# Making the high and low parts of q and k together, with DMA placing them for the scores

### Which function is being tuned?

```python
xf = x.reshape(B, C, N)                               # 8, 256, 1024
v = jnp.einsum('oc,bcn->bno', Wv, xf)
q = jnp.einsum('ic,bcn->bni', Wq, xf)                 # i: 64
k = jnp.einsum('ic,bcn->bin', Wk, xf)
relation = jnp.einsum('bni,bim->bnm', q, k) / dist
relation = jax.nn.softmax(relation, axis=-1)
y = jnp.einsum('bnm,bmo->bno', relation, v)
u = jnp.einsum('oc,bchw->bohw', Wu, y)                # then batch norm over the batch, + x, relu
# second layer: group norm, qkv, attention, projection, residual, for each image
```

### What was edited?

For each half, ScalarE copies q and k out of PSUM in one operation on 128 partitions to `q_hi`, and VectorE subtracts in one operation on 128 partitions to `q_lo`. That leaves k's parts on partitions 64 to 127 of the two buffers. For images 1 to 7 two DMA transfers per image then move k's high and low part to the lower and upper partitions of `k_parts`, and one step later two transfers copy q's high and low part from the lower to the upper partitions. The scores multiply the stationary [q high; q high] and then [q low; q low] with the moving [k high; k low]. For image 0 ScalarE and VectorE move both halves of k and double the first half of q; DMA doubles q's second half, and the transfers for that stand on SyncE's queue ahead of the loads of x for image 1.

```diff
-QK_LO_TAKEN = {key: step + (1 if key == (1, 1) else 2) for key, step in QK.items()}
-K_DOUBLED = {b: qk_step(b) + (2 if b == 1 else 3) for b in range(1, B)}
+QK_LO_TAKEN = {key: step + (1 if key[0] == 1 else 2) for key, step in QK.items()}
+K_MOVED = {b: qk_step(b) + (2 if b == 1 else 3) for b in range(1, B)}
+Q_DOUBLED = {b: step + 1 for b, step in K_MOVED.items()}
...
-        qs = sb("qs", [P, 2, N], F32R)
         kt = sb("kt", [P, 4, N], F32R)
+        k_parts, q_hi = kt[:, 0:2, :], kt[:, 2:4, :]
+        q_lo = sb("q_lo", [P, 2, N], F32R)
...
-            def double_k(b):
-
-                sp.wait_ge(k_lo_done, 2 * b + 2)
-                slots = slice(2 * (b % 2), 2 * (b % 2) + 2)
-                sp.dma_start(kt[0:INTER, slots, :].bitcast(F32), kt[INTER:P, slots, :].bitcast(F32))\
-                    .then_inc(k_twice, 16)
+            def move_k(b):
+
+                sp.wait_ge(qk_lo_done, 2 * b + 2)
+                for part, source in enumerate((q_hi, q_lo)):
+                    sp.dma_start(k_parts[part * INTER:(part + 1) * INTER, b % 2, :].bitcast(F32),
+                                 source[INTER:P, b % 2, :].bitcast(F32)).then_inc(k_moved, 16)
+
+            def double_q(b):
+
+                sp.wait_ge(k_moved, 32 * b)
+                for q in (q_hi, q_lo):
+                    sp.dma_start(q[INTER:P, b % 2, :].bitcast(F32),
+                                 q[0:INTER, b % 2, :].bitcast(F32)).then_inc(q_twice, 16)
+
+            def double_rest_of_q0():
+
+                sp.wait_ge(k0_hi_moved, 2)
+                sp.wait_ge(k0_lo_moved, 2)
+                for q in (q_hi, q_lo):
+                    sp.dma_start(q[INTER:P, 0, half(1)].bitcast(F32),
+                                 q[0:INTER, 0, half(1)].bitcast(F32)).then_inc(q0_rest_twice, 16)
...
+            double_rest_of_q0()
             for h in range(2):
                 load_x(1, h)
...
-                for b in at_step(K_DOUBLED, g):
-                    double_k(b)
+                for b in at_step(K_MOVED, g):
+                    move_k(b)
+                for b in at_step(Q_DOUBLED, g):
+                    double_q(b)
...
             def scores_0(n):
                 b, t = divmod(n, NT)
-                if b == 0 and t % (NT // 2) == 0:
-                    pe.wait_ge(q_lo_done, t // (NT // 2) + 1)
-                elif t == 0:
-                    pe.wait_ge(q_lo_done, 2 * b + 2)
-                    pe.wait_ge(k_twice, 16 * b)
+                if n == 0:
+                    pe.wait_ge(q0_hi_twice, 1)
+                    pe.wait_ge(q0_lo_twice, 1)
+                elif n == NT // 2:
+                    pe.wait_ge(q0_rest_twice, 32)
+                elif b > 0 and t == 0:
+                    pe.wait_ge(q_twice, 32 * b)
...
                     if n == 0:
-                        pe.wait_ge((k0_hi_twice, k0_lo_twice)[part], h + 1)
-                    last = mm(s_ps[n % 2][:, h, :], qs[:, b % 2, rows(t)],
-                              kt[:, 2 * (b % 2) + part, half(h)], part == 0, part == 1)
+                        pe.wait_ge(k0_hi_moved, h + 1)
+                        pe.wait_ge(k0_lo_moved, h + 1)
+                    last = mm(s_ps[n % 2][:, h, :], (q_hi, q_lo)[part][:, b % 2, rows(t)],
+                              k_parts[:, b % 2, half(h)], part == 0, part == 1)
...
-            def take_k(b, h):
+            def take_qk(b, h):
                 act.wait_ge(qk_proj, 2 * b + h + 1)
-                copy(kt[INTER:P, 2 * (b % 2), half(h)], m_ps[INTER:P, h, :]).then_inc(k_hi_done, 1)
-
-            def take_q(b, h):
-                copy(qs[0:INTER, b % 2, half(h)], m_ps[0:INTER, h, :]).then_inc(q_hi_done, 1)
+                copy(q_hi[:, b % 2, half(h)], m_ps[:, h, :]).then_inc(qk_hi_done, 1)
...
-            take_k(0, 0)
-            take_q(0, 0)
-            double_k0(0, 0)
-            double_k0(1, 0)
-            take_k(0, 1)
-            double_k0(0, 1)
-            double_k0(1, 1)
-            take_q(0, 1)
+            take_qk(0, 0)
+            move_k0_hi(0)
+            act.wait_ge(k0_hi_moved, 1)
+            act.wait_ge(qk_lo_done, 1)
+            copy(q_hi[INTER:P, 0, half(0)], q_hi[0:INTER, 0, half(0)].bitcast(F32))\
+                .then_inc(q0_hi_twice, 1)
+            take_qk(0, 1)
+            move_k0_hi(1)
...
-            def take_k_lo(b, h):
-                dve.wait_ge(k_hi_done, 2 * b + h + 1)
-                less_hi(kt[INTER:P, 2 * (b % 2) + 1, half(h)], m_ps[INTER:P, h, :],
-                        kt[INTER:P, 2 * (b % 2), half(h)]).then_inc(k_lo_done, 1)
-
-            def take_q_lo(b, h):
-                dve.wait_ge(q_hi_done, 2 * b + h + 1)
-                less_hi(qs[INTER:P, b % 2, half(h)], m_ps[0:INTER, h, :],
-                        qs[0:INTER, b % 2, half(h)]).then_inc(q_lo_done, 1)
+            def take_qk_lo(b, h):
+                dve.wait_ge(qk_hi_done, 2 * b + h + 1)
+                less_hi(q_lo[:, b % 2, half(h)], m_ps[:, h, :], q_hi[:, b % 2, half(h)])\
+                    .then_inc(qk_lo_done, 1)
+
+            def move_k0_lo(h):
+
+                dve.wait_ge(qk_lo_done, h + 1)
+                nc.vector.tensor_copy(k_parts[INTER:P, 0, half(h)],
+                                      q_lo[INTER:P, 0, half(h)].bitcast(F32)).then_inc(k0_lo_moved, 1)
...
-            take_k_lo(0, 0)
-            take_q_lo(0, 0)
+            take_qk_lo(0, 0)
+            move_k0_lo(0)
+            dve.wait_ge(k0_lo_moved, 1)
+            nc.vector.tensor_copy(q_lo[INTER:P, 0, half(0)], q_lo[0:INTER, 0, half(0)].bitcast(F32))\
+                .then_inc(q0_lo_twice, 1)
             dve.wait_ge(shift_ps, 1)
             nc.vector.tensor_copy(shift[:, :], a_ps[:, 0, 0:C]).then_inc(shift_ready, 1)
-            take_k_lo(0, 1)
+            take_qk_lo(0, 1)
+            move_k0_lo(1)
             for g in range(TILES + A_LAG + 1):
                 if g < TILES:
                     scale_scores(g)
-                if g == 0:
-                    take_q_lo(0, 1)
```

More of the change, by code:

```diff
@@ L202, in attention_blocks @@
         tok0_loaded = sem("tok0_loaded")
-        k_hi_done, k_lo_done, k0_hi_twice, k0_lo_twice, k_twice, q_hi_done, q_lo_done = (
-            sem(s) for s in ("k_hi_done", "k_lo_done", "k0_hi_twice", "k0_lo_twice", "k_twice",
-                             "q_hi_done", "q_lo_done"))
+        qk_hi_done, qk_lo_done, k_moved, q_twice = (
+            sem(s) for s in ("qk_hi_done", "qk_lo_done", "k_moved", "q_twice"))
+        k0_hi_moved, k0_lo_moved, q0_hi_twice, q0_lo_twice, q0_rest_twice = (
+            sem(s) for s in ("k0_hi_moved", "k0_lo_moved", "q0_hi_twice", "q0_lo_twice",
+                             "q0_rest_twice"))
         mean_set, shift_ps, shift_ready, tok_shifted, v_hi_done, v_lo_done = (
@@ L379, in project_qk @@
                 if b >= 1:
-                    pe.wait_ge(q_lo_done, 2 * b + h - 1)
+                    pe.wait_ge(qk_lo_done, 2 * b + h - 1)
                 pe.wait_ge(x_loaded[h], 16 * (b + 1))
@@ L442, in gram_tile @@
                 if j == 0:
-                    pe.wait_ge(q_lo_done, 2 * min(b + 3, B))
+                    pe.wait_ge(qk_lo_done, 2 * min(b + 3, B))
                     if b == 0:
@@ L734, in exponentials, with move_k0_hi @@
                     .then_inc(exps[0], 1)
[L736 to L740, removed]
-            take_k(0, 0)
-            take_q(0, 0)
-            double_k0(0, 0)
-            double_k0(1, 0)
-            take_k(0, 1)
-            double_k0(0, 1)
-            double_k0(1, 1)
-            take_q(0, 1)
+            def move_k0_hi(h):
+                act.wait_ge(qk_hi_done, h + 1)
+                copy(k_parts[0:INTER, 0, half(h)], q_hi[INTER:P, 0, half(h)].bitcast(F32))\
+                    .then_inc(k0_hi_moved, 1)
+            take_qk(0, 0)
[6 more added lines that the diff above has]
+            move_k0_hi(1)
             for h in range(2):
@@ L777, in _ @@
                 for b, h in at_step(QK_TAKEN, g):
-                    take_k(b, h)
-                    take_q(b, h)
+                    take_qk(b, h)
                 for b, pair in at_step(V_SPLIT, g):
@@ L978, in _ @@
                 for b, h in at_step(QK_LO_TAKEN, g):
-                    take_k_lo(b, h)
-                    take_q_lo(b, h)
+                    take_qk_lo(b, h)
                 for i in at_step(Z_TAKEN_DVE, g):
```

### Where does the old version spend its time?

One profiled execution on the slowest core, in us unless ns is written; L12 is line 12 of the kernel. 1 busy time (PEld: TensorE's weight loads), 2 busy tenths in 40 slices (PEclk: granted clock), 3 DMA queues, 4 the chain that ended last, 5 costly groups with the idle time before them and its releaser, 6 DMA issues.

```text
span 411.9 us, 7363 instructions; the slowest of 8 cores (408.9 to 411.9 us)
## 1 busy us (share of the span) xinstructions
PE 393.0 (95%) x2660; PEld 352.7 (86%) x2660; DVE 331.9 (81%) x530; ACT 269.9 (66%) x454; POOL 246.5 (60%) x143
## 2 busy tenths in 40 slices
PE   7677998999999999999999999999999999999996
PEld 5346888988997999899889979999999987888896
DVE  0499989888988999698989978979975258687973
ACT  1676887777678768667886877578866335435551
POOL 0655789787788769776968886678755210012320
PEclk9999999999999999999999999999999999999999
DMA  6849869757854885587478646856664000033442
GB/s 177 298 103 246 239 153 269 190 130 200 219 152 111 248 223 133 123 247 204 111 203 214 180 102 155 207 116 139 169 190 103 0 2 0 2 66 92 101 127 76
DMA packets 49907, 62.03 MB, mean 151 GB/s; under 512 B 5520, under 2 KB 45072, under 8 KB 49424
## 3 DMA queue, kind: packets, MB, share of 16 engines
q1 hardware_dynamic: 48880, 60.78, 56.4%
q10 hardware_dynamic: 992, 0.79, 0.8%
HBM read 19.60 MB, written 1.05 MB: 50 GB/s over the span
## 4 chain that ended last, share of the span: by engine, by line
PE 71%; DVE 18%; DMA 4%; issue 3%; ACT 2%; SPq 0%; POOL 0%; ACTq 0%; DVEq 0%
PE a_ps L368 41%; PE m_ps L368 15%; PE s_ps L368 14%; DVE turned L902 7%; DVE pexp L881 3%; DMA tok<-x_tok_dram 3%; DVE pt_lo L910 2%; DVE neg_max L1100 2%; DMA pt<-turned 1%; PE s_ps L503 1%; DVE kt L868 1%; ACT pexp L810 1%; DVE qs L868 1%; SPq L280 0%; DVE kt L1087 0%
## 5 line engine op out<-in xcount | busy, mean ns | idle before, releaser
L1165 POOL TENSOR_TENSOR pt_lo<-pt,pt_hi 128x1024 fp32r<-128x1024 f32 (+2 forms) x50 | 114.1, 2282 | 91.6 <-ACT pt_hi L682 91.3
L902 DVE STREAM_TRANSPOSE turned<-pexp 128x1024 f32<-128x1024 f32 x71 | 147.1, 2071 | 2.4 <-ACT pexp L810 2.4
L368 PE MATMUL a_ps<-v,pt_hi 128*128 128x256 f32 x752 | 137.6, 283 | 3.7 <-POOL pt_lo L1165 2.9
L368 PEld LDWEIGHTS a_ps<-v,pt_hi 128*128 128x128 f32 x752 | 118.2, 190 | 8.2 <-POOL pt_lo L1165 4.2
L368 PE MATMUL a_ps<-v,pt_lo 128*128 128x256 f32 x376 | 106.2, 282 | 0.0
L732 ACT ACTIVATE pexp<-pexp,neg_max 128x1024 f32<-128x1024 f32 x64 | 73.6, 1150 | 38.5 <-DVE neg_max L886 38.4
L881 DVE CUSTOM_DVE_ANT_0 pexp<-s_ps,fixed 128x1024 f32<-128x1024 f32 x64 | 78.0, 1219 | 15.3 <-PE s_ps L368 15.2
L368 PE MATMUL s_ps<-kt,qs 128*128 128x512 f32 x256 | 76.6, 420 | 2.5 <-DVE row_max L881 1.4
L682 ACT ACTIVATE pt_hi<-pt 128x1024 fp32r<-128x1024 f32 (+4 forms) x57 | 53.3, 946 | 30.9 <-DMA pt<-turned 30.3
L368 PEld LDWEIGHTS a_ps<-v,pt_lo 128*128 128x128 f32 x376 | 71.6, 191 | 0.0
L1165 POOL TENSOR_TENSOR in_lo<-pt,in_hi 128x1024 fp32r<-128x1024 f32 x21 | 50.6, 2408 | 22.4 <-ACT in_hi L682 22.4
(11 more groups left out here) (129 smaller groups left out, 470.0 us busy)
## 6 DMA issues: line engine op xcount, KB each, us to landing
pt<-turned SPq DMA_DIRECT2D x280, 128.0 KB, 2.7
x_raw<-x_dram SPq DMA_DIRECT2D x16, 512.0 KB, 4.8
tok<-x_tok_dram SPq DMA_DIRECT2D x15, 512.0 KB, 6.2
kt<-kt SPq DMA_DIRECT2D x7, 512.0 KB, 5.0
tok<-qkv_w_dram SPq DMA_DIRECT2D x1, 768.0 KB, 5.2
out_dram<-u SPq DMA_DIRECT2D x3, 256.0 KB, 2.1
fixed<-consts_dram SPq DMA_DIRECT2D x1, 576.0 KB, 14.0
fixed<-consts_dram SPq DMA_DIRECT2D x1, 512.0 KB, 12.9
```

The source lines that it names most:

```text
L368: return nc.tensor.matmul(o, a, b, start=start, stop=stop)
L902: nc.vector.transpose(turned_32[:, slot, :, :, :].rearrange("p q a c -> p a q c"), pexp[:, n % 2, :].rearrange("p (a r q) -> p a q r", a=N ...
L1165: nc.gpsimd.tensor_tensor(by_quadrants(pt_lo, layer, n, part), by_chunks(layer, n, part), by_quadrants(pt_hi, layer, n, part).bitcast(F32) ...
```

### How fast was the old version?

| | before |
|---|---|
| time, median of 3 (lowest to highest) | 415.54 us (414.65 to 456.62) |
| the profiled execution | 413.72 us |
| span in the profile, slowest core | 411.9 us |
| TensorE matmul busy | 393.0 us (95%) |
| VectorE busy | 331.9 us (81%), 530 instructions |
| ScalarE busy | 269.9 us (66%), 454 instructions |
| GpSimd busy | 246.5 us (60%) |
| chain that ended last | TensorE 71%, VectorE 18%, DMA 4% |
| k's doubling by DMA | 7 issues of 512.0 KB, 5.0 us from issue to landing |
| loads of x by DMA | 16 issues of 512.0 KB, 4.8 us from issue to landing |

### Faster or slower?

Change in run time: +0.71%.

| | before | after |
|---|---|---|
| time, median (lowest to highest) | 415.75 us (414.65 to 456.62) | 419.73 us (417.01 to 434.33) |
| the profiled execution | 413.72 us | 417.01 us |
| span in the profile, slowest core | 411.9 us | 415.2 us |
| VectorE busy | 331.9 us | 319.2 us |
| ScalarE busy | 269.9 us | 258.7 us |

The ratio of after to before is 1.0071, with a 95% interval of 1.0041 to 1.0100: slower by some 3 us. The highest time of each column belongs to an execution in which some cores ran at a lower granted clock; the medians above count it and the ratio leaves it out, so differences between kernels are best read from the ratios.

A forecast was written before the change was run, and what follows sets the result against it. The prediction took VectorE to bound 20 to 60 us and TensorE the rest of the first layer. Its terms, -0.7 - 0.8 + 0.1 - 0.5, gave about -1.9 us: 413.6 us, between 411.0 and 416.5.

The forecast's parts named there:

- the doubled traffic: Images after the first: four transfers per image for one, claimed to have several steps of time before the next image's scores.
- The strongest way to the other side: Loads of image 1's x, queued behind k's wait and two transfers, land after 24 us; kernel ends at 418 us.
- The slack of about 2 us: Image 1's projection ran at 21.95 us, tile 3's scaling starts only at 27.00 us, so lateness of about 2 us is free.
- That VectorE bounds the stretch from 20 to 60 us: Between 20 and 60 us VectorE, busy 38.02 of 40 us, sets the pace; TensorE does so afterwards.
- The gain at the start: VectorE-bound start: 0.7 us from image 0's second-half q subtraction, 0.8 from two image 1 subtractions, less 0.1 lost.
- The term of 0.1 us: Ahead of tile 0, VectorE copies k's low part instead of ScalarE and both parts are awaited together: perhaps 0.1 us lost.
- The gain of the steady part: TensorE-bound, 60 us to first layer's end: only idle time returns, waits for q's low part being 2.1 us; gain 0.5 us.
- The work taken from VectorE: One subtraction per half instead of two of 0.69 us; over sixteen halves 11 us less, counting fully only at the start.

### Why was the prediction wrong?

The forecast was 413.6 us, 1.9 us faster; the kernel took 419.73 us against 415.75, a ratio of 1.0071, and lay beyond the range's end of 416.5.

**The main cause.** For image 1 the operands of the scores now take two transfers one behind the other, k moved and then q doubled over k's old place. On the slowest core they land at 47.9 us, while TensorE is ready for tile 8, the first tile of image 1, at 43.75. It waits 3.7 to 5.0 us in every core, and behind the wait its granted clock is 0.50 to 0.59 over 4 us. With image 1's q doubling left out alone the kernel took 411.75 us, a ratio of 0.990 to before, against 1.007 with it. With the doubling kept and the wait filled with 20 small matmuls the clock stayed at 1.00, and the kernel took 415.40 us, a ratio of 0.9997: the lower clock is 1 to 4 us of the loss.

**The step that failed** was the sentence that the doubled traffic "has several steps of time before the next image's scores". A step is one tile of the loop, eight to an image. For images 2 to 7 the sentence holds: there k moves at step 3 of 8 and q at step 4, and no core waits for them. Image 1 is projected late and has steps 4 and 5 of 8. And steps of different engines aren't the same time: the queue's step 5 begins when VectorE has turned tile 4, and the moves of that tile went out until 42.96 us on the slowest core, when TensorE was at the end of step 7. The trace of the kernel before would have told it. Its single transfer landed at 44.3 us on core 2, beside scores that began at 44.36: over the eight cores the room was 0.1 to 2.5 us, and the two pairs of transfers took 9.3 to 10.1 us from the first issue to the last landing, where the single one took 4.7 to 7.3.

**The strongest way to the other side** named image 1's x, held up behind image 0's transfers. It was a side matter: two of eight cores waited for that x, 0.3 and 2.2 us. With those loads put first the kernel took 417.35 us, a ratio of 1.0043 that lies inside the interval of the kernel after, and the wait before tile 8 stayed at 3.8 to 4.8 us. The slack of about 2 us that the prediction gave this path was there: tile 3's scores began 2.0 us late and tile 7's 0.7 us early, and in the kernel with image 1's q doubling left out six of eight cores waited 0.5 to 3.6 us for that x, and it still took only 411.75 us. The path did point to the right queue. The doubling of q also holds up image 2's x: with the doubling sent elsewhere and nobody waiting for it TensorE waited 1.7 to 2.7 us for that x, and the kernel took 415.70 us, only level with before.

**That VectorE bounds the stretch from 20 to 60 us**, read from its 38.02 busy us of 40, fits the first tiles, where a delay of 2.0 us was made good, and misled for tile 8. A late operand there is not absorbed by VectorE's backlog: the kernel before with image 1's k doubled one step later took 420.84 us, a ratio of 1.0124, and kept 5.4 of its 5.9 us of delay to the last tile.

**The gain at the start** was put at 0.7 + 0.8 - 0.1, 1.4 us; 0.7 us was measured at tile 7. The term of 0.1 us, for VectorE's copy of k's low part in place of ScalarE's and for awaiting both parts together, was too small. VectorE's copy took 0.42 to 1.55 us for the second half of k, depending on the core, where ScalarE's took 0.63, and TensorE waited 1.5 to 2.6 us there, where it had waited 0.7 to 1.1. Tile 1's scores began 0.3 us late. How the rest of the 0.7 us divides was not tested.

**The gain of the steady part** was put at 0.5 us, against 2.1 us of waits for q's low part. It was 3.1 us from tile 9 to tile 63. The wait for it in the matmuls of the Gram matrix (z times its own transpose, for the batch norm) went altogether, and each image takes about 0.45 us less (37.6 for 38.1 us), 2.7 us over six images. Most of what is left came between tiles 9 and 16, where the kernel before with its late doubling made good 0.5 us too. A short wait seemed to cost TensorE more than its idle time (0.28 us shown, 0.51 us lost between two tiles); why it does was not tested.

**The work taken from VectorE** was sized rightly, 11 us forecast and 22.0 - 10.8 = 11.2 measured in the subtractions, of which 2.3 us came back as three copies. Most of it was off the path that sets the end.

### What carries over to other kernels?

Before a dependent transfer is added, take from the trace the landing of the present one and the start of its reader, image by image: schedule tables count steps, and here one image had fewer of them than the rest. Two dependent pairs of transfers of 256 KB cost 9.3 to 10.1 us from the first issue to the last landing here, whatever work they save the engines. And a wait of 4 us on TensorE should be priced with the slower clock behind it, here some 2 us more between the first two tiles after it; ask too what else stands behind the waiting entry on the same queue.

### What did the runs show of the hardware?

An operation on 128 partitions took what one on 64 takes: 0.60 us for 128x512 and 0.59 for 64x512 on ScalarE, 0.69 for both on VectorE. That was expected. What wasn't is VectorE's copy of 64x512 from SBUF to SBUF, which took 0.42 us before GpSimd had begun on it, and 1.44 us beside GpSimd's subtractions of 1.3 us each, while VectorE's subtraction out of PSUM, begun at 15.15 beside the same work, kept its 0.69 us (timeline of the kernel after, core 1):

```profile
11.18 0.42 DVE L952 CAST kt<-q_lo 64x512 fp32r<-64x512 f32 x1
...
13.31 5.14 POOL L1173 TENSOR_TENSOR tok<-tok,shift 128x512 f32<-128x512 f32 x4 [12.87 <-DVE shift L990]
...
15.15 0.69 DVE L889 TENSOR_TENSOR q_lo<-m_ps,kt 128x512 fp32r<-128x512 f32 x1 [1.92 <-ACT kt L707]
...
15.88 1.44 DVE L952 CAST kt<-q_lo 64x512 fp32r<-64x512 f32 x1
```

Taken one by one, GpSimd's third operation here ended at 17.04 us and the copy at 17.32. In seven of the eight cores the second copy, of 0.70 to 1.55 us, ended 0.28 to 0.29 us behind the end of the GpSimd operation during which it began; in core 7 it began 0.07 us before such an end and took 0.42 us.

The Trainium skill, page "SBUF — State Buffer", section "SBUF: two separate sides", says that VectorE and GpSimd share a pair of ports, an exclusive lock that goes to whichever starts first for its whole instruction; VectorE needs it in a mode that uses two ports, or with two inputs in SBUF beside a GpSimd operation that reads SBUF. These rows agree with a copy that had to wait for a GpSimd operation to end, and with a subtraction that has only one input in SBUF and need not; no run took the GpSimd work away, so that cause is argued and not shown.

The other surprise is how far a single transfer's landing scatters: before's doubling of image 1's k took 5.5, 7.3 and 5.2 us from issue to landing on cores 1, 2 and 4 of the same execution.
